# Attention over heads moved to masked 128x128 fp16-half products on TensorE, with projection and router in the same loop

## The chip, the cores and the metric

The kernel runs on one core of one Trainium2 chip. The metric is device time in microseconds (us), the median of three runs. The engines are named PE (TensorE), DVE (VectorE), ACT (ScalarE), POOL (GpSimd) and SP (SyncE, which only issues DMAs here).

## What is computed

One block of a small vision transformer over 8 x 513 tokens of 256 features. A class token stands ahead of 512 image tokens; the attention is not over tokens but over the 16 heads of each single token.

```python
h = einsum('bhid,oi,od->bho', x, tok_weighted_sum, tok_weight)     # x is (8, 512, 256, 4)
h = concatenate([cls_tok, h], axis=1)
# attention: q, k, v are (b, n, 16 heads, 16)
attn_logits = einsum('bnhd,bngd->bnhg', q, k) * C ** -0.5
attn_out = einsum('bnhg,bngd->bnhd', softmax(attn_logits), v)
h = h + transpose(attn_out, (0, 2, 1, 3)).reshape(B, N, C) @ w_out.T + b_out
# router and experts: top 2 of 8, hidden size 512
h = h + moe(layernorm(h))                # silu(z Wg + bg) * (z Wu + bu) @ Wd + bd, weighted
```

The reshape after the transpose mixes 16 tokens of one head into one row of 256, so a row of the projection needs tokens of a whole batch entry. Attention results therefore go through a DRAM tensor (`att_dram`).

## The kernel before

Tokens are cut into 33 tiles of 128 (the last holds the 8 class tokens). There are four stages, each a block of its own with its own semaphores and a barrier between blocks. Inside a stage every engine runs a software pipeline: `pipeline()` calls `step` once a tile, and `at(lag)` gives the tile that is `lag` steps behind. Each engine executes its own instructions strictly in the order written; semaphores join them.

**attend_stage** (33 tiles). PE makes `h` (L467, 8 fp32 products of 256 columns a tile), transposes the normalized rows (L459) and makes q, k and v (L448). The products q*k and prob*v are elementwise and are shared by head: DVE does 7 heads (L524, L550, L564, L575), POOL multiplies for the other 9 (L321, L313), of which DVE sums 3 (L542) and PE sums 6 with identity products (L420). ACT copies, exponentiates (L392) and normalizes. Results go to `att_dram`.

**route_stage** (33 tiles). SP reads rows of `att_dram` back; PE transposes them (L838), projects (L857, L859), DVE adds the residual (L928) and takes statistics (L934), POOL makes the inverse root (L749 to L754), ACT normalizes (L827), PE transposes again and makes the router's logits (L887), and every four tiles DVE picks the top two, PE ranks the tokens (L873 to L878) and POOL scatters the rows, two indirect DMAs a tile (L766), to the experts' places in DRAM (`routed`). In the same stage the gate and up weights of the 8 experts are split in two fp16 halves: DVE takes the largest magnitude (L903), POOL reduces it over partitions (L741, `partition_all_reduce`), ACT and DVE make the halves (L788, L922). The halves of all experts and the fp32 down weights stay in SBUF.

**expert_stage**: 40 steps of 256 rows each. PE transposes fp16 rows (L1226), does 48 fp16 products of 256 columns (L1195 to L1197) and 8 fp32 products (L1206) in a step. **combine_stage** adds both experts' rows and the residual and stores the result.

Of the kernel before, what the change touches and what calls it, by code (L numbers as in the profile page):

```python
# [39 lines left out]
DVE_HEADS, MIXED_HEADS, PE_HEADS = 7, 3, 6  # L40
SUM_HEADS = DVE_HEADS + MIXED_HEADS
# [37 lines left out]
class Chain:  # L79
# [15 lines left out]

def is_cls(ts, ring=RING):

    return isinstance(ts[0], int) and ts[0] * ring + ts[1] == NT - 1


def rows_of(ts, ring=RING):
    return B if is_cls(ts, ring) else P


def at_tile(ts):

    return ts[0] * TRING + ts[1], ts[1], rows_of(ts, TRING)
# [22 lines left out]
def rows_at(ap, start, n):  # L130

    return ap[start:start + n, :] if isinstance(start, int) else ap[bass.ds(start, n), :]


def of_tile(t, n, r):

    return t[0:r, n, :] if isinstance(n, int) else t[0:r, bass.ds(n, 1), :].rearrange("p a c -> p (a c)")


def dyn_row(ap, n):  # L140

    if isinstance(n, int):
        return ap[n]
    return ap[bass.ds(n, 1)].rearrange("a p n -> (a p) n")


def vit_block(nc, x_t, cls, tok_w, tok_ws, w_qkv, b_qkv, w_o, b_o, w_router, w_gu, b_gate, b_up,
              w_down, b_down, ident, upper, table, steps, out):
    with ExitStack() as ctx:
        ctx.enter_context(nc.allow_low_precision("fp16 halves of fp32 values; masks of zeros and ones"))  # L150

        def sb(name, shape, dt=F32):
            return ctx.enter_context(nc.sbuf_tensor(name, shape, dt))

        routed = nc.dram_tensor("routed", [E * REG + TR, ROW], F32, kind="Internal").ap()
        expert_out = nc.dram_tensor("expert_out", [OUT_ROWS, C], F32, kind="Internal").ap()
        att_dram = nc.dram_tensor("att_dram", [B, NH, S + 1, HD], F32, kind="Internal").ap()

        h = sb("h", [P, NT, C])
        banks = [ctx.enter_context(nc.psum_tensor(f"bank{i}", [P, 512], F32)) for i in range(8)]  # L160

        later = dict(
            wo=(sb("wo", [P, KC, C]), w_o),
            bo=(sb("bo", [3, C]), b_o.broadcast_to([3, C])),
            wr=(sb("wr", [P, KC, E]), w_router),
            tab=(sb("tab", [P, T_COLS]), table),
            id32=(sb("id32", [P, P]), ident),
            upper32=(sb("upper32", [P, P]), upper),
            steps_in=(sb("steps_in", [1, NJ + NR]), steps),
            bu=(sb("bu", [P, E * MC]), b_up),  # L170
            bg=(sb("bg", [P, E * MC]), b_gate),
            down=(sb("down", [P, E * MC * C]), w_down),
            bd=(sb("bd", [P, E * C]), b_down.broadcast_to([P, E * C])),
        )
        attend_stage(nc, banks, later, x_t, cls, tok_w, tok_ws, w_qkv, b_qkv, h, att_dram)
        with ExitStack() as experts:
            def expert_sb(name, shape, dt=F32):
                return experts.enter_context(nc.sbuf_tensor(name, shape, dt))

            kept = {name: t for name, (t, _) in later.items()} | dict(  # L180
                gu_hi=expert_sb("gu_hi", [P, E * GU], F16),
                gu_lo=expert_sb("gu_lo", [P, E * GU], F16),
                inv_scale=expert_sb("inv_scale", [P, E]),
                id16=expert_sb("id16", [P, P], F16),
                step_tab=expert_sb("step_tab", [1, 2 * NJ], I32),
                banks=banks,
            )
            route_stage(nc, kept, w_gu, h, att_dram, routed)
            expert_stage(nc, kept, routed, expert_out)
        combine_stage(nc, expert_out, h, out)  # L190


def attend_stage(nc, banks, later, x_t, cls, tok_w, tok_ws, w_qkv, b_qkv, h, att_dram):
# [3 lines left out]
    H_BANK, QK_BANK, V_BANK, Z1T_BANK = banks[0:4]  # L197
    L_BANK, A_BANK = banks[4:6], banks[6:8]
    id32, ident = later["id32"]
    with ExitStack() as ctx:  # L200
# [6 lines left out]
        xs = sb("xs", [P, 2, XC * P])  # L207
        wtok = sb("wtok", [P, XC, C])
        wqkv = sb("wqkv", [P, KC, 3 * C])
        bqkv = sb("bqkv", [3, 3 * C])  # L210
        ones16 = sb("ones16_a", [3, P], BF16)
        half = sb("half", [P, 1])
        stats = sb("stats", [P, RING, 3])
        squares = sb("squares", [P, C])
        rstd = sb("rstd", [P, 2, 3])
        z1 = sb("z1", [P, 2, C])
        z1t = sb("z1t", [P, 2, KC, P])
        qkv = sb("qkv", [P, TRING, 3 * C])
        prod = sb("prod", [P, DVE_HEADS * NH * HD])
        mixed_q = sb("mixed_q", [P, 2, MIXED_HEADS * NH * HD])  # L220
        mixed_v = sb("mixed_v", [P, 2, MIXED_HEADS * NH * HD])
        pq = sb("pq", [P, 2, HD, PE_HEADS * NH])
        pv = sb("pv", [P, 2, NH, PE_HEADS * HD])

        tokw = prod[:, 0:D1 * C].rearrange("p (d c) -> p d c", d=D1)
        tokws = prod[:, D1 * C:(D1 + KC) * C].rearrange("p (k c) -> p k c", k=KC)
        bias_rest = pq[0:3, 0, :, :].rearrange("p d a -> p (d a)")[:, 0:3 * C]
        bias_parts = sb("bias_parts", [3, 3, 3 * C], BF16)
        logits = sb("logits", [P, RING, NH * NH])
        lmax = sb("lmax", [P, NH])  # L230
        prob = sb("prob", [P, 2, NH * NH])
        psums = sb("psums", [P, NH])
        pinv = sb("pinv", [P, RING, NH])
        att = sb("att", [P, TRING, C])

        first_consts, consts, later_consts = sem("first_consts"), sem("consts"), sem("later_consts")
        filled, wtok_ready, bias_split = sem("filled"), sem("wtok_ready"), sem("bias_split_a")
        x_loaded = [sem("x_loaded0"), sem("x_loaded1")]
        cls_loaded, h_done, h_copied = sem("cls_loaded"), sem("h_done"), sem("h_copied")
        stats_done, eps_added, root_done, rstd_done = (sem(n) for n in ("stats_done", "eps_added", "root_done", "rstd_done"))  # L240
        mean_done = sem("mean_done")
        z1_done, z1t_done, z1t_copied = sem("z1_done"), sem("z1t_done"), sem("z1t_copied")
        qkv_done, qkv_copied = sem("qkv_done"), sem("qkv_copied")
        pq_done, pq_summed, logits_gathered, logits_summed = (sem(n) for n in ("pq_done", "pq_summed", "logits_gathered", "logits_summed"))
        logits_done, prob_done = sem("logits_done"), sem("prob_done")
        mixed_q_done, mixed_q_summed, mixed_v_done, mixed_v_summed = (sem(n) for n in ("mixed_q_done", "mixed_q_summed", "mixed_v_done", "mixed_v_summed"))
        values_gathered = sem("values_gathered")
        pv_done, pv_summed, prod_done, att_summed = (sem(n) for n in ("pv_done", "pv_summed", "prod_done", "att_summed"))
        att_done = sem("att_done")
        att_stored = [sem(f"att_stored{s}") for s in range(TRING)]  # L250
        links = {n: sem(f"{n}_link") for n in ("qk", "max", "sum")}

        N_CONSTS = 16 * 3
        block = ctx.enter_context(nc.Block())

        def run(eng, step):
            pipeline(eng, NT, 2, 8, TRING + 6, step, odd=1, ring=TRING)

        @block.sync
        def _(sp):  # L260
            def load(dst, src, s):
                sp.dma_start(dst, src).then_inc(s, 16)

            load(tokw[:, :, :], tok_w.unsqueeze(0).broadcast_to([P, D1, C]), first_consts)
            load(tokws[:, :, :], tok_ws, first_consts)
            for t in range(2):
                load(xs[:, t, :], x_t[t], x_loaded[t])
            load(h[0:B, NT - 1, :], cls.broadcast_to([B, C]), cls_loaded)
            load(id32[:, :], ident, consts)
            load(wqkv[:, :, :], w_qkv, consts)  # L270
            load(bqkv[:, :], b_qkv.broadcast_to([3, 3 * C]), consts)

            def step(at, u, m):
                if (ts := at(-2)) and isinstance(ts[0], int) and at_tile(ts)[0] == 4:
                    for name, (dst, src) in later.items():
                        if name != "id32":
# [324 lines left out]
def route_stage(nc, kept, w_gu, h, att_dram, routed):  # L601
# [7 lines left out]
    with ExitStack() as ctx:  # L609
# [722 lines left out]
```

## Time and profile before

| | |
|---|---|
| median of 3 runs (lowest to highest) | 1257.25 us (1255.96 to 1260.14) |
| span of the profiled execution | 1256.5 us; its own time is not given apart from this span |
| busy: PE, DVE, POOL, ACT | 962.2, 775.1, 684.2, 354.4 us |
| mean granted TensorE clock | 0.834 of 2.4 GHz |

How to read it: the profile records one execution. An engine's busy time is the time in which it had an instruction running; the granted clock is 1.00 at 2.4 GHz and 0.50 at 1.2 GHz. One fp32 product in the code is two matmul records in the trace (an fp32 transpose is one); a fp16 product is one record. Busy shares over the whole span mix four stages with different limits, so each stage is read by itself below.

### The profile page before, as it was taken

The numbers are of one execution on the slowest core, as the hardware profiler recorded it, in microseconds if no ns is written. First come the engines' busy times: TensorE is split into PE (matmuls) and PEld (weight loads), VectorE is DVE, ScalarE is ACT, GpSimd is POOL, SyncE is SP. The second block draws the span as 40 slices with busy tenths as digits, with TensorE's granted clock in tenths as the row PEclk, the third lists the DMA queues.
The fourth block names the chain that finished last, engine by engine and source line by source line (L and its number), as shares of the span: only waits on it lengthen the run. The fifth ranks groups of instructions, "written<-read, shape, count | busy, mean of one in ns | idle before, by whom it ended". The sixth has DMA issues, their size and how long they took to land. (4 is left out here: it accounts for less than half of the span.)

```text
span 1256.5 us, 19345 instructions
## 1 busy us (share of the span) xinstructions
PE 962.2 (77%) x5339; PEld 767.0 (61%) x5340; DVE 775.1 (62%) x1190; ACT 354.4 (28%) x795; POOL 684.2 (54%) x497
## 2 busy tenths in 40 slices
PE   6898888888888877646555555239999999999940
PEld 4667767666677665424433333228888888888830
DVE  2599999999999999974544444513332232332316
ACT  2222222222222221003433333214444444444410
POOL 1799999999999999741344444611212212122110
PEclk9899999999999988765555555559999999999975
DMA  5411111111111100031122222231121111111119
GB/s 188 178 51 39 46 43 42 43 43 43 44 43 42 25 9 6 8 74 51 67 84 85 84 84 85 77 110 52 53 60 51 50 59 51 56 53 54 36 36 366
DMA packets 100889, 83.93 MB, mean 67 GB/s; under 512 B 71975, under 2 KB 80470, under 8 KB 99558
## 3 DMA queue, kind: packets, MB, share of 16 engines
q1 hardware_dynamic: 89622, 62.22, 16.8%
q0 software_dynamic: 6976, 16.89, 3.9%
q10 hardware_dynamic: 4240, 4.20, 0.9%
q8 instruction: 24, 0.39, 0.1%
q14 instruction: 27, 0.22, 0.1%
HBM read 55.62 MB, written 29.74 MB: 68 GB/s over the span
## 5 line engine op out<-in xcount | busy, mean ns | idle before, releaser
L1112 POOL DMA_INDIRECT expert_out<-yw,zg x80 | 78.9, 986 | 309.4 <-ACT yw L1141 297.2
L1173 DVE SCALAR_TENSOR_TENSOR hid<-bank,bu,sg 128x256 f32<-128x256 f32 x160 | 77.4, 484 | 215.4 <-ACT sg L1133 215.4
L1195 PE MATMUL bank<-zt,gu_hi 128*128 128x256 f16 x640 | 175.8, 275 | 1.2 <-ACT zt L1148 1.2
L1196 PE MATMUL bank<-zt,gu_hi 128*128 128x256 f16 x640 | 175.7, 275 | 0.0
L1197 PE MATMUL bank<-zt,gu_lo 128*128 128x256 f16 x640 | 175.6, 274 | 0.0
L420 PE MATMUL bank<-pq,id 128*128 128x192 f32 (+1 forms) x528 | 120.2, 393 | 71.2 <-POOL pq L321 71.2
L1206 PE MATMUL bank<-down,hid 128*128 x640 | 159.9, 383 | 0.0
L420 PEld LDWEIGHTS bank<-pq,id 128*128 128x128 f32 (+1 forms) x528 | 107.5, 229 | 85.3 <-POOL pq L321 67.6
L1133 ACT ACTIVATE sg<-bank,bg,inv_scale 128x256 f32<-128x256 f32 x160 | 90.2, 564 | 180.1 <-PE bank L1197 151.9
L467 PE MATMUL bank<-wtok,xs 128*128 128x256 f32 x512 | 122.0, 393 | 16.0 <-DVE wtok L482 8.9
L564 DVE TENSOR_TENSOR prod<-prob,qkv 128x1792 f32<-128x1792 f32 (+1 forms) x33 | 128.1, 3881 | 0.0
L313 POOL TENSOR_TENSOR pv<-prob,qkv 128x1536 f32<-128x1536 f32 (+1 forms) x33 | 120.7, 3659 | 0.0
L1206 PEld LDWEIGHTS bank<-down,hid 128*128 128x128 f32 x640 | 112.2, 190 | 11.3
L467 PEld LDWEIGHTS bank<-wtok,xs 128*128 128x128 f32 x512 | 99.0, 199 | 29.5 <-DVE wtok L482 8.6
L321 POOL TENSOR_TENSOR pq<-qkv 128x1536 f32<-128x1536 f32 (+1 forms) x33 | 114.7, 3477 | 0.0
L321 POOL TENSOR_TENSOR mixed_q<-qkv 128x768 f32<-128x768 f32 (+1 forms) x33 | 111.7, 3385 | 5.4 <-ACT qkv L359 5.4
L420 PE MATMUL bank<-pv,id 128*128 128x192 f32 (+1 forms) x528 | 98.1, 342 | 12.3 <-POOL pv L313 10.5
L448 PE MATMUL bank<-wqkv,z1t 128*128 128x512 f32 (+2 forms) x264 | 102.6, 511 | 0.0
L420 PEld LDWEIGHTS bank<-pv,id 128*128 128x128 f32 (+1 forms) x528 | 90.3, 196 | 16.6 <-POOL pv L313 11.1
L524 DVE TENSOR_TENSOR prod<-qkv 128x1792 f32<-128x1792 f32 (+1 forms) x33 | 74.7, 2264 | 21.9 <-ACT qkv L359 21.9
L766 POOL DMA_INDIRECT routed<-zx,slot x66 | 68.3, 1035 | 29.8 <-issue 28.9
L313 POOL TENSOR_TENSOR mixed_v<-prob,qkv 128x768 f32<-128x768 f32 (+1 forms) x33 | 70.2, 2127 | 8.5 <-DVE att L542 6.9
(154 smaller groups left out, 1546.2 us busy)
## 6 DMA issues: line engine op xcount, KB each, us to landing
xs<-in_x_t SPq DMA_DIRECT2D x32, 512.0 KB, 3.3
zg<-routed SPq DMA_DIRECT2D x40, 258.0 KB, 2.6
gu_in<-in_w_gu SPq DMA_DIRECT2D x8, 1024.0 KB, 4.8
eo<-expert_out SPq DMA_DIRECT2D x8, 1024.0 KB, 14.2
down<-in_w_down SPq DMA_DIRECT2D x1, 4096.0 KB
att_dram<-att SPq DMA_DIRECT2D x32, 128.0 KB, 3.0
att_rows<-att_dram SPq DMA_DIRECT2D x32, 128.0 KB, 4.6
result<-eo ACTq DMA_DIRECT2D x8, 512.0 KB
```

What stands on the lines that cost most here:

```text
L313: pool.tensor_tensor(dst, p_.unsqueeze(2).broadcast_to(shape), v_.unsqueeze(1).broadcast_to(shape), ALU.mult).then_inc(done, 1)
L321: pool.tensor_tensor(dst, q_.unsqueeze(2).broadcast_to(shape), k_.unsqueeze(1).broadcast_to(shape), ALU.mult).then_inc(done, 1)
L420: last = pe.matmul(bank[0:r, 0:2 * PE_HEADS * NH], id32[0:r, 0:r], products[:, i:i + 2, :].rearrange("p i a -> p (i a)"), start=i == 0, st ...
L448: last = pe.matmul(bank[0:r, 0:hi - lo], z1t[:, s % 2, c, 0:r], wqkv[:, c, lo:hi], start=False, stop=c == KC - 1)
L467: last = pe.matmul(H_BANK[:, 0:C], xs[:, s % 2, c * P:(c + 1) * P], wtok[:, c, :], start=c == 0, stop=c == XC - 1)
L564: dve.tensor_tensor(prod[0:r, :].rearrange("p (h d g) -> p h d g", h=DVE_HEADS, d=HD), p_[:, 0:DVE_HEADS, :].unsqueeze(2).broadcast_to([r, ...
L1112: pool.indirect_dma_start(out=expert_out[:, :], out_offset=bass.IndirectOffsetOnAxis(ap=zg[:, s, t, ROW - 1:ROW].bitcast(U32), axis=0), in ...
L1133: act.activation(sg[:, c, :], GU_BANK[c][:, 0:TR], ACT.Silu, scale=inv_scale[:, bass.ds(e, 1)], bias=bg[:, bass.ds(e * MC + c, 1)]).then_i ...
L1195: pe.matmul(dst, hi, z_hi, start=k == 0, stop=False)
L1196: pe.matmul(dst, hi, z_lo, start=False, stop=False)
L1197: last = pe.matmul(dst, lo, z_hi, start=False, stop=k == KC - 1)
L1206: last = pe.matmul(Y_BANK[t][:, 0:C], hid[:, s % 2, c, t * P:(t + 1) * P], down[:, bass.ds(e * (MC * C) + c * C, C)], start=c == 0, stop=c ...
```

## The change

attend_stage and route_stage become one stage over 17 groups of two tiles (`pair_of(g)`; group 0 is the class tile), in a loop written out on every engine for i from -1 to 18. Iteration i does the attention of group i, makes q, k and v of group i+1, the tokens of group i+2, and the projection of the tiles of `att_tiles(i)`, two tiles three groups behind; transposes and router for `z2_tiles(i)` come one iteration later.

Attention of a group is 32 blocks. A block holds 8 tokens x 16 heads, 128 rows. `qst` and `kst` hold high and low fp16 halves of q and k stacked over 56 rows, 8 of which are mask rows that drive the product of different tokens to a large negative number. PE makes the 128x128 logits of a block with the query stationary (`logits`, L683), DVE takes the row maximum (`largest`, L888, 4 blocks an instruction), splits it in two fp16 rows that a DMA stores into `qst`; then PE makes the logits transposed with the maximum subtracted (`keyed`, L696), ACT exponentiates (L580, 4 blocks an instruction) and PE multiplies the fp32 probabilities, stationary, with v and a column block of ones (`values`, L713, 32 columns), which gives the sums too. DVE divides (`normalize`). The operands of L683 and L696 are read with 32 fp16 elements between columns. `qst`, `kst` and `vb` are filled by DMA, the latter through a DRAM tensor.

The split weights are stored to DRAM and read back in the expert stage, 1.5 MB an expert with the down weights, ahead of steps 0 to 7. The table of steps now counts at least one step for every expert, so that step n never needs a later expert's weights than n. The steps' own products are the same.

The diff, cut to its core; in it, in this order, POOL's loop, PE's functions and the middle of its loop, three pieces of DVE's loop, and SP's loads in the expert stage:

```diff
-DVE_HEADS, MIXED_HEADS, PE_HEADS = 7, 3, 6
+TK, KB = NH // 2, P * 2 // NH
+KA = 2 * KB
+BLK = 4
+NB = KA // BLK
...
-                    keys(ts, SUM_HEADS, PE_HEADS, pq[0:r, s % 2, :, :].rearrange("p d (h g) -> p h g d", h=PE_HEADS), pq_done)
...
+            for i in range(-1, LAST + 2):
+                if i >= 0 and i % 2 == 0 and (e := i // 2) < E:
+                    weight_max(e)
+                if i <= LAST:
+                    for g in routed_in(i - 1):
+                        scatter(g)
+                for n in pair_of(i + 2):
+                    root(n)
+                for n in att_tiles(i):
+                    root2(n)
...
+            def keyed(g, b, x):
...
+                for j in range(1 if g == 0 else BLK):
+                    last = pe.matmul(L_BANK[x % 2][:, j * P:(j + 1) * P], kst[0:MROWS, s, :, b * BLK + j], qst[0:MROWS, s, :, b * BLK + j],
+                                     start=True, stop=True)
...
+            def values(g, b, x):
...
+                    last = pe.matmul(PV_BANK[tau][:, kk * 2 * HD:(kk + 1) * 2 * HD], prob[:, x % PR, j, :], pair, start=True, stop=True)
...
+            def project(n, k_before):
...
+                wait(pe, h2_done, n)
...
+                for n in atts[0:1]:
+                    project(n, k_now)
+                for n in atts[1:]:
+                    transpose_att(n)
+                    project(n, k_now)
+                for b, x in enumerate(todo):
+                    keyed(i, b, x)
+                    if b >= 1:
+                        values(i, b - 1, x - 1)
...
+                if i >= 0 and i % 2 == 0 and (e := i // 2) < E:
+                    weight_size(e)
+                for n in ahead[0:1]:
+                    layer_stats(n)
+                if early:
+                    copy_v(i + 1, 0)
+                for n in ahead[0:1]:
+                    layer_norm(n)
...
+                if i >= 0 and i % 2 == 0 and (e := i // 2) < E:
+                    weight_scale(e)
...
+                for n in atts[0:1]:
+                    residual(n)
...
+                    if isinstance(n, int) and n < E:
+                        load_weights(n)
```

PE's order, one tile of the attend stage before (the names in a row are the tile written, then the tiles read; x8 is eight in a row):

```order
L446 MATMUL bank<-bias_parts,ones_a 128x256
L448 MATMUL bank<-wqkv,z1t 128x256 x2
L459 MATMUL bank<-id,z 128x128 x2
L467 MATMUL bank<-wtok,xs 128x256 x8
L420 MATMUL bank<-pq,id 128x192 x8
L420 MATMUL bank<-pv,id 128x192 x8
```

PE's order now, the middle of a steady iteration, from the last logits to the first values (the projection rows L754 and L756 stand here twice, for the two tiles):

```order
L683 MATMUL bank<-kst,qst 128x128 x8
L746 MATMUL bank<-wtok,xs 128x256 x8
L737 MATMUL bank<-wv,z1t 128x256 x2
L662 MATMUL bank<-id,rows 128x128 x2
L737 MATMUL bank<-wv,z1t 128x256 x2
L746 MATMUL bank<-wtok,xs 128x256 x8
L754 MATMUL bank<-bo_parts,ones 128x256
L756 MATMUL bank<-wo,attt 128x256 x2
L662 MATMUL bank<-id,rows 128x128 x2
L754 MATMUL bank<-bo_parts,ones 128x256
L756 MATMUL bank<-wo,attt 128x256 x2
```

The identity sums are gone; all 64 block products and 32 value products of a group stand in one queue with the tokens, the projections and the router.

POOL's order before, around a weight's reduction in the route stage (ISA rows are the change of POOL's program and the reduction itself):

```order
L741 ISA
L741 ISA gmax<-gmax 128x1 [waits gmax_done]
L766 DMA routed<-zx,slot 35136x258 [waits slot_done,rows_copied,weights_done]
L766 DMA routed<-zx,slot 35136x258
L749 ISA
L749 TENSOR_SCALAR rstd<-mv 128x1 [waits stats2_done,z2_done]
```

POOL's order now in an even iteration from i = 6 on:

```order
L509 ISA
L509 ISA gmax<-gmax 128x1 [waits gmax_done]
L502 DMA routed<-zx,slot 35136x258 [waits rows_copied,slot_done,weights_done]
L502 DMA routed<-zx,slot 35136x258 x7
L483 ISA
L483 TENSOR_SCALAR rstd<-mv 128x1 [waits z1_done,stats_done]
L485 TENSOR_TENSOR rstd<-rstd,half 128x1 [waits eps_added]
```

The eight scatters of a group now stand together between the reduction and the inverse root of the tokens two groups ahead (`root`), where before two scatters stood there.

## Rows read from the trace of the kernel before

**Rows 1.** Windows by stage: us, then PE, PEld, DVE, ACT, POOL busy, clock, DMA share

```profile
0.00:55.60 55.60, 38.20 (x136) 27.58 (x138) 20.53 (x25) 12.17 (x39) 18.89 (x25) 0.91 0.54 197
55.60:555.60 500.00, 414.69 (x1830) 326.42 (x1828) 492.38 (x421) 95.25 (x294) 476.71 (x212) 0.92 0.15 35
555.60:832.00 276.40, 137.55 (x495) 92.46 (x495) 129.44 (x486) 84.97 (x182) 109.77 (x180) 0.51 0.25 86
832.00:1208.00 376.00, 371.67 (x2880) 320.57 (x2880) 111.64 (x239) 161.09 (x279) 76.89 (x78) 0.99 0.17 51
1208.00:1256.50 48.50, 0.14 (x1) 0.00 (x0) 21.10 (x20) 0.91 (x2) 1.97 (x2) 0.54 0.71 260
```

**Rows 2.** Waits: who waited for whom, us in total, times, longest

```profile
PE bank L420 <- POOL pq L321: 71.2, 29, 6.7
```

**Rows 3.** Timeline, PE at full clock: start, us, instruction, count

```profile
23.88 3.62 PE L467 MATMUL bank<-wtok,xs 128*128 128x256 f32 x16
474.08 0.38 PE L459 MATMUL bank<-id,z 128*128 128x128 f32 x2
675.49 0.56 PE L887 MATMUL bank<-wr,z2t 128*128 128x8 f32 x4
957.59 0.61 PE L1226 MATMUL bank<-id,zg 128*128 128x128 f16 x8
```

**Rows 4.** Timeline, PE at half clock (route stage, and the expert stage's start)

```profile
583.87 0.86 PE L887 MATMUL bank<-wr,z2t 128*128 128x8 f32 x4
...
589.43 2.08 PE L859 MATMUL bank<-wo,attt 128*128 128x256 f32 x4
...
835.11 1.03 PE L1226 MATMUL bank<-id,zg 128*128 128x128 f16 x8 [24.00 <-DMA zg<-routed]
```

**Rows 5.** Windows of PE alone: us, busy (records), clock, DMA share, GB/s

```profile
463.00:466.00 3.00, 2.72 (x8) 0.50 0.00 0
467.00:468.00 1.00, 1.00 (x7) 0.81 0.40 42
584.00:596.00 12.00, 12.00 (x43) 0.50 0.17 64
676.00:677.00 1.00, 1.00 (x7) 1.00 0.38 132
677.00:678.00 1.00, 0.59 (x3) 1.00 0.29 107
678.00:679.00 1.00, 0.00 (x0) 1.00 0.07 25
679.00:680.00 1.00, 0.60 (x4) 0.50 0.03 8
```

**Rows 6.** Groups by form, DVE and ACT: busy us, mean ns, idle before

```profile
L512 DVE TENSOR_REDUCE lmax<-logits 128x16 f32<-128x256 f32 x32 | 13.1, 409 | 0.1
L942 DVE SCALAR_TENSOR_TENSOR zx<-z,zx 128x256 f16<-128x256 f32 x32 | 13.1, 410 | 17.9 <-ACT zx L802 17.9
L399 ACT ACTIVATE qkv<-bank 128x512 f32<-128x512 f32 x32 | 19.1, 597 | 161.6 <-PE bank L448 161.6
```

**Rows 7.** Timeline, DVE and POOL around two of the eight weight reductions

```profile
566.33 2.25 DVE L903 TENSOR_REDUCE gmax<-gu_in 128x1 f32<-128x2048 f32 x1
573.59 0.38 POOL L741 PARTITION_ALL_REDUCE gmax<-gmax  x1 [5.65 <-issue]
...
747.21 0.38 POOL L741 PARTITION_ALL_REDUCE gmax<-gmax  x1 [5.89 <-issue]
747.78 1.20 POOL L766 DMA_INDIRECT routed<-zx,slot  x1 [0.20 <-issue]
749.29 0.96 POOL L766 DMA_INDIRECT routed<-zx,slot  x1 [0.30 <-issue]
757.48 0.25 POOL L749 TENSOR_SCALAR rstd<-mv 128x1 f32<-128x1 f32 x1 [7.23 <-issue]
```

**Rows 8.** DMA issues: KB each, median us from issue to landing

```profile
att_dram<-att SPq DMA_DIRECT2D x32, 128.0 KB, 3.0
```

**Rows 9.** Timeline, the last scatter of the route stage on POOL

```profile
822.98 0.85 POOL L766 DMA_INDIRECT routed<-zx,slot  x1 [0.30 <-issue]
```

More of the change, by code:

```diff
@@ L175, in vit_block @@
[L175 to L189, printed above, removed]
@@ L245, in attend_stage @@
[L245 to L250, printed above, removed]
@@ L891, in _, with transpose_att @@
-            run(pe, step)
+                    last = pe.transpose(T2_BANK[:, c * P:c * P + r], z2[0:r, n % ZR, c * P:(c + 1) * P], id32[0:r, 0:r])
+                last.then_inc(t2_done, 1)
+            def transpose_att(n):
+                r = rows_in(n)
+                if n == CLS:
+                    pe.wait_ge(cls_rows_loaded, 16)
+                    src = rows_c[:, :]
+                else:
+                    b = n // TPB
+                    pe.wait_ge(rows_loaded[b % 2], 16 * (b // 2 + 1))
+                    src = rows[:, b % 2, n % TPB, :]
+                wait(pe, t2_copied, t2_order["att", n])
+                for c in range(KC):
+                    last = pe.transpose(T2_BANK[:, c * P:c * P + r], src[:, c * P:(c + 1) * P], id32[0:r, 0:r])
+                last.then_inc(t2_done, 1)
@@ new lines, in make_v, with tokens @@
+            def make_v(g, v):
+                pe.wait_ge(q_split, 2 * g + 2)
+                wait(pe, v_copied, 2 * g + v)
+                for k in range(KC):
+                    last = pe.matmul(QV_BANK[:, v * C:(v + 1) * C], z1t[:, k, v * P:(v + 1) * P], wv[:, k, :], start=k == 0, stop=k == KC - 1)
+                last.then_inc(v_done, 1)
+            def tokens(n):
+                pe.wait_ge(x_loaded[n % XR], 16 * (n // XR + 1))
+                wait(pe, h_copied, n)
+                if n % 2 == 0:
+                    wait(pe, norm_done, through(n // 2 - 2))
+                for c in range(XC):
+                    last = pe.matmul(H_BANK[:, 0:C], xs[:, n % XR, c * P:(c + 1) * P], wtok[:, c, :], start=c == 0, stop=c == XC - 1)
+                last.then_inc(tok_done, 1)
@@ new lines, in route @@
+            def route(unit, y_before, k_before):
+                u = unit[0] // 2
+                pe.wait_ge(t2_copied, t2_order["z2", unit[-1]] + 1)
+                wait(pe, h2_done, y_before)
+                wait(pe, k_split, k_before)
+                wait(pe, rl_read, u)
+                for n in unit:
+                    r = rows_in(n)
+                    at_ = (n % TRING) * E
+                    for c in range(KC):
+                        last = pe.matmul(KY_BANK[0:r, at_:at_ + E], z2t[:, n % 2, c, 0:r], wr[:, c, :], start=c == 0, stop=c == KC - 1)
+                last.then_inc(rl_done, 1)
@@ new lines, in ranking @@
+            def ranking(g):
+                s0, tiles, r = group_of(g)
+                pe.wait_ge(mask_done, g + 1)
+                pe.wait_ge(z1t_copied, through(min(NG - 1, 2 * g + 6)))
+                wait(pe, rank_read, g)
+                pe.matmul(Z1T_BANK[0:r, 0:tiles * E], upper16[0:r, 0:r], mask16[0:r, 0:tiles, :], start=True, stop=tiles == 1)
+                for t in range(1, tiles):
+                    pe.matmul(Z1T_BANK[0:r, t * E:tiles * E], ones16[0:r, 0:r], mask16[0:r, 0:tiles - t, :], start=False, stop=t == tiles - 1)
+                for t in range(tiles):
+                    last = pe.matmul(Z1T_BANK[:, TPB * E:(TPB + 1) * E], ones16[0:r, :], mask16[0:r, t, :], start=t == 0, stop=t == tiles - 1)
+                last.then_inc(rank_done, 1)
```

1424 lines of the change are left out of this document (756 added, 668 removed).

## Prediction

> **What bounds the kernel now.** I read the windows by stage first [rows 1]. The stages have different limits. In the attend stage's steady part (500 us) DVE is busy for 492 us and POOL for 477, PE for 415: the elementwise heads set the pace, and PE waits for POOL's products 29 times, 71.2 us in all [rows 2]. The route stage takes 276 us with no engine half loaded, PE at half clock throughout (0.51). The expert stage is PE's alone (371.7 of 376 us at full clock), and the last 48.5 us are transfers and sums. The change rewrites the first two stages, from 0 to 832 us, and leaves 424.5 us (376.0 + 48.5) almost as they are. So the question is when the expert stage's PE starts: at 832 us now. Everything that the change adds goes to PE, and the work is in the order of one queue.
>
> **PE's prices.** At full clock an fp32 product of 256 columns costs 3.62 / 8 = 0.45 us, a transpose 0.19, an fp32 product with 128x128 weights and few columns 0.56 / 2 = 0.28, and an fp16 128x128 product 0.61 / 8 = 0.08 [rows 3]. At half clock the narrow fp32 one costs between 0.86 / 2 = 0.43 and twice 0.28 = 0.56, I take 0.49; the fp16 one 1.03 / 8 = 0.13; the wide one 0.90, twice 0.45, where the row gives 2.08 / 2 = 1.04 with the tail of the last [rows 4].
>
> **One iteration, two tiles, in three parts.**
> Part 1, logits: 32 fp16 products, 8 transposes, 4 router products, 8 products for q and k. Full clock: 2.6 + 1.5 + 1.1 + 3.6 = 8.8 us; half: 4.2 + 3.0 + 2.0 + 7.2 = 16.4. DVE works against it: a maximum over 512 elements lies between 0.409 us for 256 [rows 6] and 2.25 for 2048 [rows 7], by line 0.67, eight of them 5.4; the six low halves at 0.41 [rows 6] 2.5. These alternate with PE through two banks, so the part ends on PE at about 10 us at full clock, the split maximum about 2.5 later. The transfer of the maximum (3.0 us for a larger one of 64 B pieces [rows 8]) lies under part 2.
> Part 2: 16 token products, 4 for v, 4 transposes, 2 projections of 1.1: 7.2 + 1.8 + 0.8 + 2.2 = 12.0, with waits for copies 13.5. Without the projection (i = 1, 2) 9.3.
> Part 3: 32 fp16 and 32 value products. Full clock 32 x (0.08 + 0.28) = 11.5, half 32 x (0.13 + 0.49) = 19.8, each + 0.8 for the first exponential (0.6 us for 512 elements [rows 6]); the other seven lie under PE.
>
> **What the clock does in part 3** decides most. From 463 us, in the identity sums of 192 columns, PE ran at half clock for three us and was rising at 467; in the route stage it worked 12.0 of 12.0 us from 584 to 596 and stayed at 0.50: that work is narrow products, transposes and one third wide ones, much of it weight loading. And once, at full clock, 1.59 us of such work followed by 1.4 us of idleness ended at 0.50 [rows 5]. Part 3 is more of that kind than any stretch here: four of five of its us are 32-column products behind fp32 weight loads. No row shows the clock held by such work, so I take it that it is lost some 4 us into part 3 and comes back in the middle of part 1, by q and k (256 columns). That gives part 1 12 us, part 3 17.5 us in an iteration that came in at full clock: an odd iteration takes 12 + 13.5 + 17.5 = 43 us.
>
> **The wait that even iterations gain.** In iterations 0 to 14 POOL reduces a weight's maximum, and from 6 on it then issues 8 scatters before `root`. The trace shows what that costs: POOL's `L741` starts 5.65 to 5.89 us after its last operation, whether the maximum was there or not (566.33 + 2.25 = 568.6, started 573.59); this change of program can lie in POOL's idle time now. The way back costs 7.23 us after the last scatter [rows 7], and stands in front of `root`. Scatters take 1.20, then 0.96 + 0.30: 8 make 10.2 us. DVE stands at `layer_norm` for that root; behind it in DVE's queue are the copy of v, the weight's scale, and the first `residual`, on which PE's second `project` waits, and behind that all of part 3. Counted: maximum split at 15, largest weight + 2.3 = 17.3, reduction 0.4, scatters 10.2, way back 7.2, root 0.9: 36.0. DVE's five steps 3.2: 39.2; the second projection, after PE idled since about 27, at half clock 2.1; part 3 at half clock 20.6: 62 us. In i = 4 there are no scatters: 52. In i = 0 and 2 nothing of PE's waits behind the root.
>
> **The sum.** i = 1 and 2: 12 + 9.3 + 17.5 = 39 each, 78. i = 3: 43. i = 4: 52. Five odd ones (5 to 13) 215, five even ones (6 to 14) 310. i = 15 without tokens 36. i = 16, without q, k, v, tokens and weight: 8 + 8 + 20 = 36. Together 770. Ahead of it the masks (two operations over 4096 elements, twice 2.25 x 2 = 9 us of DVE), scales through POOL's reduction and the way back, the first tiles at half clock, and i = 0: 67 us, from my counting of the queues, bounds 55 to 80. Behind it i = 17 and 18: last attention rows out and in, two transfers of over 3.0 us and their waits, 11 us by estimate; five tiles one after the other, each as in the route stage (13 records a tile and 43 in 12.0 us [rows 5] are 3.6 us) with 0.6 for the residual's wait, 21, transposes and router 9, two rounds of choosing 7, the last 10 scatters 13; then as now 9 us from the last scatter (823.8 [rows 9]) to 832: 70 us, bounds 60 to 80. Start of the experts 67 + 770 + 70 = 907, against 832. The first weights (1.5 MB at the last stage's 260 GB/s [rows 1] are 5.8 us) come about 5 us later than PE wants them; the later ones have 9.4 us a step (376 / 40) and are hidden, and if they were not, each late one would cost its lateness up to 7 times. 907 + 5 + 424.5 = 1336.5; the profile's span lies 0.75 below the median, so 1337 us.
>
> **Rivals.**
> (1) The clock is held in part 3, and after a stall it is back in 4 us. For it: the attend stage, 83% busy, ran at 0.92 [rows 1]; PE issues without a gap in part 3. Against: rows 5. Odd 10 + 13.5 + 12.3 = 35.8, even 14.8 + 18.7 + 3.2 + 2.1 + 14 = 52.8, i = 4 42.6; all together 638. 67 + 638 + 70 + 5 + 424.5 = 1204.5: faster by 4%. It decides at 4 us saved of each iteration: at 690 us in the loop the change is even.
> (2) The clock is held while PE works and lost in the stalls only: odd 37.8 (part 1 begins at half clock), even 38.8 + 20.6 = 59.4, together 689: 1256, no change to speak of.
> (3) The block products cost twice what the contiguous ones do, as both operands are read with 64 bytes between columns, while each operand in rows 3 and 4 is contiguous; so nothing here bounds it from above but the doubling that I take, and below it is nothing. 64 x 0.08 = 5.1 us an iteration, 84 in all: 1421 on the forecast, 1289 on (1).
> The Trainium skill, Advanced Engine Details and Errata, SBUF Cachelines, has full rate only for accesses that hit a 16-byte line twice, and names a penalty without a figure otherwise; no run here shows it, and by it (3) would be the case.
>
> **Numbers.** Forecast 0.47, (1) 0.27, (2) 0.10, (3) 0.16. The range reaches from the lower side of (1) to (3) on the forecast, 1195 to 1425. Faster by over 0.3% (what a measurement tells from no change): (1) and a part of (2), 0.31; within 0.3% 0.04; slower 0.65. The forecast alone: 1300 to 1380 by the bounds of its start, end and half-clock price.
>
> **What would show it.** In the profile after: the granted clock in the value products (0.5, or 1.00 for (1)); even iterations some 19 us longer than odd ones, with DVE waiting at the token normalization for POOL's root, and 7 us of POOL before that; L683 and L696 at 0.08 us each at full clock, or 0.16; experts' first product at about 907 us. I am wrong most if part 1 is longer than DVE and PE together make it, or if the start of the loop waits for its many small transfers.

## The result and the profile after

The changed kernel takes 1485.4 us (median of 4 runs, 1478.3 to 1487.0) against 1256.6 (4 runs): ratio 1.181, 95% interval [1.177, 1.184]. Slower, as forecast, but by 229 us where 80 were forecast, and outside the range. The profiled span is 1484.7 us, against 1336.5 in the sum.

Windows of the changed kernel by stage; the columns are those of [rows 1], and the stages are now the start with i = 0, the loop from i = 1 to 16, the rest of the routing, the experts, and the end:

```profile
0.00:65.60 65.60, 31.62 (x122) 25.18 (x123) 27.83 (x63) 7.86 (x19) 7.21 (x22) 0.97 0.65 138
65.60:981.90 916.30, 827.12 (x3316) 613.36 (x3317) 290.61 (x800) 194.84 (x368) 100.21 (x169) 0.64 0.29 70
981.90:1062.40 80.50, 24.89 (x96) 15.62 (x96) 25.70 (x131) 10.25 (x27) 22.33 (x28) 0.50 0.23 76
1062.40:1435.00 372.60, 369.53 (x2875) 319.61 (x2876) 111.58 (x238) 161.55 (x279) 76.84 (x78) 0.99 0.26 87
1435.00:1484.70 49.70, 1.29 (x6) 0.70 (x5) 21.23 (x21) 0.91 (x2) 1.97 (x2) 0.54 0.69 254
```

In the loop PE is busy for 827 of 916 us, DVE for 291: the bound has moved from the elementwise heads to PE's queue. Against the forecast the start is 65.6 (67), the loop 916.3 (770), the rest of the routing 80.5 (70), experts and end 422.3 (429.5 with the late weights). So 146 of the 148 us missing are in the loop; the differences of the other stages cancel nearly.

Windows of an odd iteration (parts 1, 2, 3) and of an even one (parts 1, 2, stall, then projection with part 3):

```profile
399.30:416.40 17.10, 17.10 (x65) 11.23 (x64) 7.36 (x16) 5.29 (x11) 0.00 (x0) 0.64 0.52 125
416.40:429.80 13.40, 12.09 (x55) 9.52 (x54) 7.98 (x39) 2.62 (x6) 2.22 (x6) 1.00 0.61 94
429.80:452.60 22.80, 22.80 (x105) 18.30 (x105) 5.68 (x13) 6.11 (x10) 1.16 (x3) 0.55 0.39 141
578.40:595.30 16.90, 16.90 (x66) 11.41 (x65) 7.31 (x16) 4.25 (x10) 0.00 (x0) 0.69 0.14 24
595.30:606.60 11.30, 10.82 (x50) 8.77 (x49) 4.62 (x8) 1.15 (x3) 5.55 (x7) 1.00 0.49 95
606.60:620.80 14.20, 0.07 (x1) 0.01 (x1) 2.44 (x12) 0.38 (x1) 3.82 (x7) 0.60 0.16 43
620.80:645.90 25.10, 25.08 (x102) 19.55 (x102) 3.52 (x10) 6.11 (x10) 2.44 (x5) 0.50 0.06 13
```

Part 2 is what was forecast (13.4 us, forecast 13.5). Parts 1 and 3 are 5 us longer each (17.1 and 22.8, forecast 12 and 17.5), and PE has no gap in them: its instructions themselves are longer. The clock is lost in part 3 and comes back in part 1, as forecast.

Timeline of PE in the odd iteration (start, us, instruction, count), some rows that answer to [rows 3] and [rows 4]; L683 are the logits, L696 the keyed products, L713 the values (two records each), L721 and L730 make q and k:

```profile
400.13 2.04 PE L683 MATMUL bank<-kst,qst 56*128 56x128 f16 x8
...
406.85 3.76 PE L721 MATMUL bank<-z1t,wqk 128*128 128x256 f32 x8
...
412.50 1.99 PE L730 MATMUL bank<-z1t,wqk 128*128 128x256 f32 x8
414.42 2.03 PE L683 MATMUL bank<-kst,qst 56*128 56x128 f16 x8
...
445.25 1.11 PE L696 MATMUL bank<-qst,kst 58*128 58x128 f16 x4
446.29 1.92 PE L713 MATMUL bank<-vb,prob 128*128 128x32 f32 x8
```

q's four products of 256 columns take 3.76 us, at half clock; k's 1.99, at full. The logits ahead of them and behind them take the same: 2.04 and 2.03 us for 8, 0.255 us each, at either clock. The forecast had 0.08 and 0.13. The values take 1.92 / 4 = 0.48, at half clock (0.49 forecast).

The even iteration's stall, timeline of POOL, DVE and PE (idle time ahead of an instruction and what ended it in brackets):

```profile
599.20 0.38 POOL L509 PARTITION_ALL_REDUCE gmax<-gmax  x1 [41.01 <-DVE gmax L1002]
599.91 1.20 POOL L502 DMA_INDIRECT routed<-zx,slot  x1 [0.33 <-issue]
...
609.00 0.96 POOL L502 DMA_INDIRECT routed<-zx,slot  x1 [0.30 <-issue]
617.19 0.25 POOL L483 TENSOR_SCALAR rstd<-mv 128x1 f32<-128x1 f32 x1 [7.23 <-issue]
...
618.16 0.41 DVE L875 TENSOR_SCALAR z<-h,mv,rstd 128x256 f32<-128x256 f32 x1 [17.68 <-POOL rstd L485]
...
620.82 0.37 PE L754 MATMUL bank<-bo_parts,ones 3*128 3x256 bf16 x1 [14.15 <-issue]
```

and the waits of PE of which this is one (us in total, times, longest):

```profile
PE bank L754 <- issue: 70.3, 6, 14.3
```

This is the chain of the forecast: the change of program ahead of the reduction is hidden in POOL's idle time, eight scatters, 7.23 us of way back, root, DVE's steps, the second projection.

### The profile page after: what moved, and what is told of

Its sections match the earlier page's. It is cut to its first block and busy times, and to the rows that moved or that the text cites. A ratio compares the mean times of both kernels' runs of the same rounds, so it can differ in the third digit from the quotient of the medians.

```text
span 1484.7 us, 20500 instructions
## 1 busy us (share of the span) xinstructions
PE 1254.5 (84%) x6413; PEld 974.5 (66%) x6414; DVE 476.9 (32%) x1251; ACT 375.4 (25%) x695; POOL 208.6 (14%) x299
## 5 line engine op out<-in xcount | busy, mean ns | idle before, releaser
L713 PEld LDWEIGHTS bank<-vb,prob 128*128 128x128 f32 x1026 | 222.3, 322 | 45.8 <-issue 45.8
L713 PE MATMUL bank<-vb,prob 128*128 128x32 f32 x1026 | 236.9, 397 | 0.5 <-ACT prob L580 0.5
L1308 PE MATMUL bank<-zt,gu 128*128 128x256 f16 x640 | 175.3, 274 | 3.1 <-DMA down<-in_w_down 3.1
L1309 PE MATMUL bank<-zt,gu 128*128 128x256 f16 x640 | 175.3, 274 | 0.0
L1310 PE MATMUL bank<-zt,gu 128*128 128x256 f16 x640 | 175.3, 274 | 0.0
L580 ACT ACTIVATE prob<-bank,att_scale 128x512 f32<-128x512 f32 (+1 forms) x129 | 88.4, 685 | 317.8 <-PE bank L696 317.8
L696 PE MATMUL bank<-qst,kst 58*128 58x128 f16 x513 | 139.6, 409 | 0.0
L683 PE MATMUL bank<-kst,qst 56*128 56x128 f16 x513 | 130.7, 408 | 0.2 <-DVE nmx L888 0.2
L746 PEld LDWEIGHTS bank<-wtok,xs 128*128 128x128 f32 x512 | 102.2, 202 | 20.6 <-issue 5.6
L683 PEld LDWEIGHTS bank<-kst,qst 56*128 56x128 f16 x513 | 69.8, 149 | 58.2 <-issue 22.5
L888 DVE TENSOR_REDUCE nmx<-bank 128x4 f32<-128x512 f32 (+1 forms) x129 | 85.6, 684 | 45.8 <-PE bank L683 45.8
L696 PEld LDWEIGHTS bank<-qst,kst 58*128 58x128 f16 x513 | 66.0, 152 | 34.5 <-issue 7.5
L754 PE MATMUL bank<-bo_parts,ones 3*128 3x256 bf16 (+1 forms) x33 | 10.6, 321 | 76.8 <-issue 70.3
L1309 PEld LDWEIGHTS bank<-zt,gu 128*128 x640 | 62.9, 98 | 15.1
## 6 DMA issues: line engine op xcount, KB each, us to landing
eo<-expert_out SPq DMA_DIRECT2D x8, 1024.0 KB, 14.3
```

Of the source, the lines that this page charges most:

```text
L580: act.activation(prob[:, x % PR, :, :].rearrange("p j m -> p (j m)")[:, 0:cols], L_BANK[x % 2][:, 0:cols], ACT.Exp, scale=att_scale[:, :]) ...
L683: last = pe.matmul(L_BANK[x % 2][:, j * P:(j + 1) * P], qst[0:LROWS, s, :, b * BLK + j], kst[0:LROWS, s, :, b * BLK + j], start=True, stop ...
L696: last = pe.matmul(L_BANK[x % 2][:, j * P:(j + 1) * P], kst[0:MROWS, s, :, b * BLK + j], qst[0:MROWS, s, :, b * BLK + j], start=True, stop ...
L713: last = pe.matmul(PV_BANK[tau][:, kk * 2 * HD:(kk + 1) * 2 * HD], prob[:, x % PR, j, :], pair, start=True, stop=True)
L746: last = pe.matmul(H_BANK[:, 0:C], xs[:, n % XR, c * P:(c + 1) * P], wtok[:, c, :], start=c == 0, stop=c == XC - 1)
L888: dve.tensor_reduce(nmx[:, b * BLK:b * BLK + blocks], L_BANK[x % 2][:, 0:blocks * P].rearrange("p (j m) -> p j m", j=blocks), AX.X, ALU.ma ...
```

## Experiments

Ratios are to the kernel before, timed beside each run. e9 was timed once, so its time carries no interval, and only its trace is read.

| run | us | ratio [95%] | what is different from the changed kernel |
|---|---|---|---|
| e1 | 1356.1 | 1.079 [1.076, 1.082] | block operands contiguous; it leaves the attention's own choice of columns out |
| e2 | 1543.7 | 1.225 [1.223, 1.228] | 16 B between columns |
| e3 | 1749.9 | 1.391 [1.389, 1.394] | 8 B between columns |
| e4 | 1416.0 | 1.126 [1.124, 1.129] | roots ahead on POOL |
| e5 | 1610.2 | 1.280 [1.277, 1.283] | e3, maxima turned |
| e6 | 1607.2 | 1.278 [1.275, 1.280] | e5 and e4 |
| e7 | 1286.8 | 1.023 [1.020, 1.025] | fp16 values |
| e8 | 1413.9 | 1.125 [1.122, 1.127] | e6 and e7 |
| e9 | 1498.6 | none | 8 B for k alone |
| e10 | 1412.9 | 1.125 [1.122, 1.129] | e5, 8 stacking transfers |
| e11 | 1329.8 | 1.059 [1.056, 1.061] | e10 and e4 |
| e12 | 1158.8 | 0.923 [0.920, 0.925] | e11 and e7 |

**e1: the operands' stride alone.** L683 is edited, and L696 likewise:

```diff
-  ... qst[0:LROWS, s, :, b * BLK + j], kst[0:LROWS, s, :, b * BLK + j],
+  ... qst[0:LROWS, s, :, :].rearrange("r p k -> r (p k)")[:, (b * BLK + j) * P:(b * BLK + j + 1) * P], (kst likewise)
```

> The changed kernel with one edit: each of the 64 block products of an iteration (both operands of L683 and L696) reads 128 neighbouring columns of the same stacks in place of every 32nd one. It multiplies other columns than the attention needs, so its output is not the attention's; the number, shape and type of the products, and everything else, stays. Theory A (the column step of 64 B costs the time): a product falls from 0.26 us to 0.08 at full and 0.13 at half clock; 64 x (0.26 - 0.105) = 10 us an iteration, 16 of them 160 us, so about 1325 us. Rival B (the product itself is dear, by its fp32 output, its bank changes or its many weight loads): 0.26 us stays, 1485. If DVE's maxima or ScalarE's exponentials take the place of PE in parts 1 and 3, less than 160 comes: 1370.

Measured 1356.1: 129 us less, where 160 were expected. The odd iteration that starts at 350.2, in windows (part 1, part 2, the first 4 us of part 3, the rest) and then in rows of PE's timeline:

```profile
350.20:362.80 12.60, 12.40 (x66) 9.53 (x65) 6.17 (x13) 4.24 (x11) 0.00 (x0) 0.65 0.50 142
362.80:376.30 13.50, 12.38 (x57) 9.47 (x56) 8.90 (x41) 3.67 (x7) 2.25 (x6) 1.00 0.80 105
376.30:380.30 4.00, 3.35 (x38) 3.05 (x37) 1.86 (x5) 1.95 (x3) 1.15 (x3) 0.91 0.17 61
380.30:393.80 13.50, 13.50 (x72) 12.26 (x69) 3.82 (x8) 4.05 (x7) 0.00 (x0) 0.50 0.64 233
```

```profile
377.55 1.05 PE L713 MATMUL bank<-vb,prob 128*128 128x32 f32 x8 [0.65 <-ACT prob L580]
378.53 0.39 PE L696 MATMUL bank<-qst,kst 58*128 58x128 f16 x4
378.86 1.31 PE L713 MATMUL bank<-vb,prob 128*128 128x32 f32 x8
...
385.05 0.60 PE L696 MATMUL bank<-qst,kst 58*128 58x128 f16 x4
385.58 1.91 PE L713 MATMUL bank<-vb,prob 128*128 128x32 f32 x8
```

At full clock four products hold PE for 0.33 us (378.53 to 378.86), 0.08 each; at half for 0.53, 0.13 each; four values take 1.05 and 1.91. The parts are 12.6, 13.5 and 17.5 us: the forecast's 12, 13.5 and 17.5. The clock falls four us into part 3. With the step taken away, the forecast's odd iteration is what runs. PE's groups of the block products in e1 (busy us, mean ns of a record, idle before and what ended it):

```profile
L696 PE MATMUL bank<-qst,kst 58*128 58x128 f16 x513 | 68.2, 283 | 0.0
L683 PE MATMUL bank<-kst,qst 56*128 56x128 f16 x513 | 60.6, 284 | 1.6 <-DVE nmx L888 1.4
```

Together they are 128.8 us, 141.5 less than in the changed kernel (its rows stand below). Some of that comes back as waits: the six stalls take 78.6 us in e1 where they took 70.3, and PE waits 9.6 us for exponentials where it waited 0.5.

**e2 and e3: how the price depends on the step.** The stacks are laid out in KG groups of 32 / KG columns (4 groups in e2, 8 in e3), the stacking transfers are issued group by group:

```diff
-        qst = sb("qst", [MROWS, 2, P, KA], F16)
+        qst = sb("qst", [MROWS, 2, KG, P, KA // KG], F16)
...
+            return a[:, k // (KA // KG), :, k % (KA // KG)]
...
+                for g in range(KG):
+                    load(dst[:, g, :, :].rearrange("d (p t) k -> d p (t k)", p=TK), flat[:, g * 4 * P // KG:(g + 1) * 4 * P // KG], s)
```

> The changed kernel with the two stacks laid out as 4 groups of 8 columns: a block's columns lie 16 B apart and not 64 B, the stacking transfers become 4 of 256 B pieces in place of one of 1 KB pieces, and DVE's low halves four shorter operations each. The computation is the same. Theory A with a price by distance: in between, 0.15 to 0.2 us a product, about 1400 us. Theory A with a line of 16 B, of which each access uses one column (as the Trainium skill has it in Advanced Engine Details and Errata, SBUF Cachelines): 0.26 us stays, 1485 to 1495. Rival B: 0.26 us in this and in the contiguous one.

> The same with 8 groups of 4 columns: a block's columns lie 8 B apart, the stacking transfers are 8 of 128 B pieces. The computation is the same. Theory A with a line of 16 B, two columns of which are now used: the contiguous price, 0.08 to 0.13 us a product, so 1325 us and up to 15 more for the transfers (48 in place of 6 in an iteration, 16 maximum transfers in place of 2, most of them hidden). Price by distance: 0.1 to 0.15. Rival B: 0.26 us stays.

The groups of the block products in the changed kernel, where L683 is the logits and L696 the keyed products:

```profile
L696 PE MATMUL bank<-qst,kst 58*128 58x128 f16 x513 | 139.6, 409 | 0.0
L683 PE MATMUL bank<-kst,qst 56*128 56x128 f16 x513 | 130.7, 408 | 0.2 <-DVE nmx L888 0.2
```

and in e2, with 16 B between columns (keyed L713, logits L700 there):

```profile
L713 PE MATMUL bank<-qst,kst 58*128 58x128 f16 x513 | 141.0, 412 | 26.8 <-DMA qst<-mxs 26.8
L700 PE MATMUL bank<-kst,qst 56*128 56x128 f16 x513 | 132.0, 412 | 5.9 <-DMA kst<-hl 5.9
```

and in e3, with 8 B:

```profile
L713 PE MATMUL bank<-qst,kst 58*128 58x128 f16 x513 | 78.9, 293 | 244.1 <-DMA qst<-mxs 244.1
L700 PE MATMUL bank<-kst,qst 56*128 56x128 f16 x513 | 72.6, 293 | 34.2 <-DMA kst<-hl 21.5 <-DVE nmx L907 12.7
```

64 and 16 B cost the same, 8 B about half. Busy time by product: 0.255 to 0.272 us in the changed kernel, 0.257 to 0.275 in e2, and 0.142 to 0.154 in e3; e1 has 0.118 to 0.133 over both clocks. A price that rises smoothly with the distance falls. So does the one by which 8 B cost as little as contiguous columns. Eight logits of e10 below, which has the 8 B layout too, first at half clock and then at full:

```profile
373.65 1.11 PE L712 MATMUL bank<-kst,qst 56*128 56x128 f16 x8
...
428.64 1.11 PE L712 MATMUL bank<-kst,qst 56*128 56x128 f16 x8
```

That is 0.14 us each at either clock, where contiguous ones cost 0.13 at half and 0.08 at full. The Trainium skill (Advanced Engine Details and Errata, SBUF Cachelines) has lines of 16 B and asks for at least two hits on a line to hide the memory's latency. The trace agrees that the step lies between 16 and 8 B. It doesn't agree that two hits are the full rate: at full clock 8 B still cost 0.14 us against 0.08.

The times went the other way, though, 58 and 265 us up. In e2 PE waits 26.8 us for the maxima, 5.9 for k's stack and 26.7 for attention rows, all transfers. In e3 the products are cheap, and PE waits 244 us for the maxima. They are stored in pieces of 8 B, and their 16 transfers, 10.25 us to issue, stand on SP's queue behind 24 of k's stack that take 16.07.

**e9: which operand.** The layout of e3 for k's stack alone. (A transfer's 0.65 us in the expectation below are read in e6, further down.)

> Only the stack of k has the 8 B layout; q's columns stay 64 B apart. In the logits k is the moving operand and q the weights, in the keyed products it is the other way round. The computation is the same. If the moving operand's reads set the price (about 2.05 ns a column; the weight loads in the changed kernel are short records of 148 ns beside products of 407): logits 0.12 to 0.14 us each, keyed 0.27 as before. If the weight loads set it: logits 0.26, keyed 0.14. The time itself says nothing, since 24 stacking transfers of 0.65 us stand in the queue that issues them.

```profile
L713 PE MATMUL bank<-qst,kst 58*128 58x128 f16 x513 | 131.0, 391 | 44.5 <-DMA qst<-mxs 44.5
L700 PE MATMUL bank<-kst,qst 56*128 56x128 f16 x513 | 74.6, 300 | 8.7 <-DMA kst<-hl 8.2 <-DVE nmx L911 0.4
```

Only the logits, where k moves, became cheap (0.145 us). The keyed ones, with the same k as weights and q moving at 64 B, cost 0.255 where they cost 0.272 in the changed kernel. So the step of the moving operand sets nearly all of the price; what the step of the weights adds is at most the other 0.02 us.

**e4: the stall.** POOL's roots and DVE's scale are moved:

```diff
+                for n in pair_of(i + 2):
+                    root(n)
+                for n in att_tiles(i):
+                    root2(n)
                 if i >= 0 and i % 2 == 0 and (e := i // 2) < E:
                     weight_max(e)
...
-                for n in pair_of(i + 2):
-                    root(n)
```

> The changed kernel with POOL's queue in another order: in each iteration root and root2 stand ahead of the weight maximum and the scatters, and DVE's weight_scale moves to the iteration's end. The computation is the same. Theory C (the stall of 14.5 us in five even iterations and its shorter one in i = 4 come from root standing behind scatters and the change of program): they go, about 75 us less, 1410 us, and the granted clock in those iterations' second part is full. Rival: the second root's wait only moves to the next place where PE waits for DVE, or DVE now waits for the weight maximum at the iteration's end and starts its maxima late: 1470 to 1485.

Measured 1416.0, 69 us less. Even iterations now take 54.5 us, as the odd ones do (55); the second projection behind the tokens of the even iteration at 512 us, on PE's timeline:

```profile
516.17 1.13 PE L756 MATMUL bank<-wo,attt 128*128 128x256 f32 x4
517.99 0.28 PE L754 MATMUL bank<-bo_parts,ones 3*128 3x256 bf16 x1 [0.47 <-ACT attt L555]
518.20 1.13 PE L756 MATMUL bank<-wo,attt 128*128 128x256 f32 x4
```

No wait of 14 us is left, and both projections run at full clock. Theory C is shown: the six stalls of the changed kernel, 70.3 us, are gone, and the gain is of their size. Smaller changes nearly cancel; one of them is a new wait of 6.9 us for a maximum. The two edits, POOL's order and the place of DVE's scale, were not tried one by one.

**e5, e6 and e8: a repair that fails.** The split maxima are turned by PE, so that they are stored in 16 pieces of 1 KB:

```diff
+                for k in range(KA // KG):
+                    last = pe.matmul(flip_bank(g)[0:2 * KG, k * P:(k + 1) * P], mxs[:, :, :].rearrange("p a (g k) -> p k (a g)", g=KG)[:, k, :],
+                                     id16[:, :], start=True, stop=True)
```

> The 8 B layout of e3, but the split maxima are turned by four products with the identity into a bank (16 rows of 512), copied by ScalarE and stored as 16 pieces of 1 KB in place of 2048 pieces of 8 B. Same computation. Theory A (e3's block products were already cheap, 0.14 to 0.15 us, and its 244 us of waits for the maxima's transfer hid that): the waits go and the time comes to that of the contiguous one, 1356, plus 16 x (four turned products 0.5 + more transfers 1) = 24: 1380. Rival: the 48 stacking transfers of 128 B pieces are what is slow, and PE waits for them instead: over 1450.

> e5 and POOL's order of e4 together. Same computation. If the block products' step (A) and the even iterations' stall (C) are separate costs, the gains add: 1380 - 69 = 1311. If they hide each other in part (a faster PE waits longer for the same root), up to 15 us less than that comes with the roots out of the way: 1295. Rival: DVE becomes the bound of part 1 once PE is faster: 1340.

> e6 with e7's edit. From 1311: 170 us less if PE stays the bound, 1140. Since block products and value products are then 64 x 0.13 + 32 x 0.13 = 12.5 us an iteration, DVE's maxima (8 x 0.69) and ScalarE's exponentials (8 x 0.69) come near: if they bound parts 1 and 3, 1180.

All three missed: 1610 (1380 expected), 1607 (1295 to 1340) and 1414 (1140 to 1180). Timeline of the queue that issues transfers (SP), in e6:

```profile
509.35 15.31 SPq L366 DMA_DIRECT2D kst<-hl  x24
524.70 1.43 SPq L366 DMA_DIRECT2D qst<-mxt  x2
```

24 transfers take 15.3 us to issue, 0.64 each, and the maxima stand behind them. PE still waits 181 us for them in e6, 76 more for attention rows behind the same queue. I had counted bytes and pieces, and not the issues. Since PE waits for this queue, taking the root's stall away (e6) gains 3 us and not 69.

**e7: fp16 values.**

```diff
-        prob = sb("prob", [P, PR, BLK, P])
+        prob = sb("prob", [P, PR, BLK, P], F16)
```

and vs, vb and v_dram likewise.

> The changed kernel with probabilities and v kept as fp16 and not fp32, so that the 512 value products are one-pass fp16 ones of 32 columns; rounding only, the rest is the same. Theory B (the clock is lost in part 3 because its work is fp32 products of few columns behind their weight loads, 0.46 us each at half clock): a value product falls to 0.08 to 0.13 us, 32 x 0.35 = 11 us an iteration, 170 in all, 1315 us; and if only those products cost the clock, it is full in part 3 and part 1, another 16 x 5 us, 1240. Rival: the clock depends on any stretch of small products, fp16 too: 0.5 stays in part 3 and 1315 to 1330 is the time.

Measured 1286.8: 199 us less, more than the price alone was expected to give, since a value product falls to 0.07 us and not 0.08 to 0.13. The group of the values, and the windows of part 3 (first 4 us, rest) and of the next part 1:

```profile
L713 PE MATMUL bank<-vb,prob 128*128 128x32 f16 x513 | 36.6, 191 | 9.5 <-ACT prob L580 9.5
```

```profile
453.40:457.40 4.00, 4.00 (x31) 2.46 (x31) 2.13 (x7) 2.06 (x3) 1.12 (x3) 0.77 0.01 4
457.40:464.10 6.70, 6.14 (x45) 3.24 (x43) 3.45 (x7) 3.97 (x7) 0.00 (x0) 0.50 0.46 148
464.10:472.00 7.90, 7.90 (x37) 5.47 (x35) 3.47 (x7) 1.61 (x5) 0.00 (x0) 0.50 0.69 273
```

The clock still falls to half in part 3, with fp16 blocks and fp16 values. So the half of theory B that blames the fp32 values for the clock falls: small products of either type lose it. The 199 us are the products' own price: in the changed kernel they hold PE for 236.9 us, here for 36.6. e4 and e7 together, on the changed kernel's own layout, were not run; by an estimate in which their gains add it would take 1217 us (1416.0 - 198.6).

**e10 to e12: the repair by another way.** q's and k's halves are written once each to memory in 128 B pieces and read back in 1 KB pieces:

```diff
+                load(halves[g % 2, t].rearrange("a p n -> p a n"), hl[:, t, :, :, :].rearrange("p h c n -> p (h c n)").rearrange("p (a n) -> p a n", a=2 * KG), spreads[t])
...
+                        load(tile[at_:at_ + HD, s, :, :, :].rearrange("d q p k -> d q (p k)"),
+                             halves[s, t, part * KG:(part + 1) * KG].rearrange("q (d p) n -> d q (p n)", d=HD), (q_stacked, k_stacked)[t])
```

> e5's layout and turned maxima, with the stacks made by one write of q's and one of k's halves to memory in 128 B pieces and three reads each of 1 KB pieces: 8 transfers an iteration in place of e5's 48. The computation is the same. Theory: e5 and e6 were bound by the queue that issues transfers (24 of them took 15.3 us, 0.64 each), not by the columns' step; then PE's waits for the turned maxima go and the time is near that of the contiguous operands, 1356, plus up to 15: 1356 to 1371. Rival: the small pieces themselves are slow, and waits for k's stack or the maxima remain: over 1420.

> e10 with POOL's order of e4. The computation is the same. From 1365: 69 us less as in e4, 1296; up to 10 less than that, since a faster PE had waited 15 us and not 14 for the root. It would still be behind the kernel before, by 3 per cent, as long as the value products run at half clock at 0.46 us.

> e11 with fp16 probabilities and v of e7. From 1296: e7 took 198 us off at a PE-bound part 3; now block and value products are 32 x 0.13 + 32 x 0.05 = 5.8 us an iteration, under ScalarE's 8 exponentials of 0.69 and their hand-overs, about 8 us, so some 30 of the 198 don't come: 1130 us, faster than the kernel before by 10 per cent. If the clock is held in parts 1 and 3 too, 1100; if the ScalarE to PE hand-over costs over 1.5 us a burst, 1170.

e10 takes 1412.9: 197 us less than e5, and the waits for the maxima are gone, so the issue queue is shown to be e5's cost. (The maxima now also stand ahead of the stacks on that queue; the number of issues and their order were not told apart.) But it is 57 us above e1, where 15 were expected. Groups of e10 on PE (keyed, logits) and the costliest of DVE:

```profile
L732 PE MATMUL bank<-qst,kst 58*128 58x128 f16 x513 | 79.0, 293 | 0.0
L712 PE MATMUL bank<-kst,qst 56*128 56x128 f16 x513 | 72.9, 293 | 20.6 <-DVE nmx L931 15.4 <-DMA kst<-qk_halves 5.2
L922 DVE SCALAR_TENSOR_TENSOR hl<-bank,bqk,hl 128x32 f16<-128x32 f32 x544 | 89.0, 241 | 67.3 <-ACT hl L589 67.3
```

The block products are 23 us dearer than e1's (151.9 against 128.8, the price of 8 B against contiguous); the low halves are 544 short operations, 89.0 us where e1 has 29.8, and PE waits 15 us (1 in e1) for maxima that stand behind them; the start is longer by 6; the turned products hold PE for 7. These make 50 of the 57; the rest stays open.

e11 is 83 us below e10 (1329.8), where e4's order alone had brought 69: e10's six stalls are 79.6 us. The time that was expected, 1296, missed by what e10 had missed. e12 is 171 us below e11 and the fastest: 1158.8 (1130 expected), 7.7% below the kernel before, with fp16 rounding of probabilities and v. Its iterations, odd and even, are 37 to 38 us long.

## Why the prediction was right in direction and wrong in size

- **What bounds the kernel, and where to cut.** Right. Experts and end hardly moved (376.0 + 48.5 [rows 1] against 372.6 + 49.7), and PE's queue sets the new first stage. The first weights came 3.1 us late (5 forecast); the start was 65.6 us (67 forecast).
- **PE's prices.** Transposes, wide products and values measured as forecast. The fp16 block product failed: it was priced from contiguous products [rows 3, 4] at 0.08 and 0.13 us, and measures 0.255 to 0.28 at either clock. This is the mis-sized term. It weighs 129 us by e1, of 148 missing; e9 puts the price on the step of the moving operand.
- **The clock.** Right in the main: in e1 it is lost some four us into part 3 (the window of 0.91, then 0.50), and mostly back by the q and k products, 9 to 15 us into an iteration. In the changed kernel it is back 10 to 17 us into most of them, as the slow logits stand ahead of q and k. In four (i = 3, 9, 12 and 14) it came only with the tokens of part 2, 20 to 23 us in, which the forecast did not have; i = 9 is the longest of the odd ones.
- **The iterations.** In e1 odd ones from i = 5 to 13 are 43.1 to 43.5 us (43 forecast), even ones 60.9 to 63.3 (62). In the changed kernel odd ones are 53.0 to 56.5 and even ones 67.4 to 69.7. The even ones are less above the forecast, since their part 3 was forecast at half clock throughout, 20.6 us, and is 22.8.
- **The even iterations' stall.** Right in its chain and its place, and nearly in its length (PE idle 12.2 to 14.3 us in i = 6 to 14, 12 forecast; 3.3 in i = 4); e4 shows that it costs 69 us.
- **The tail.** 80.5 us, 70 forecast, bound 80. Two waits there (us in total, times, longest) show what the counting left out: ScalarE's write into the ring of rows waits for a scatter, and the copy for which PE waits stands behind it. From the end of the last scatter to the experts' first product it takes 11.7 us; the forecast took 9, where [rows 9] give 832 - 823.8 = 8.2.

```profile
PE bank L648 <- ACT z2t L549: 16.9, 3, 15.8
...
ACT zx L588 <- DMA routed<-zx,slot: 13.8, 1, 13.8
```

- **Rival (3)** named the mechanism that came true. Its price did not: twice the contiguous product, 84 us, where it is three times at full clock and twice at half, because the strided read doesn't depend on the clock. Its 1421 is the sum with a doubling; with 0.26 us for each product the same sum gives 64 x (0.26 - 0.105) x 16 = 159 more than the forecast, 1496, close to the 1485 measured. Even by its own words it was too small: its 84 us double the full-clock price of 0.08 alone, and with the 0.105 between the two clocks a doubling is 64 x 0.105 x 16 = 108, 1445, outside the range. The chance of 0.16 was too low and its upper end, "nothing here bounds it from above but the doubling that I take", was made the end of the range: an unbounded cost was given a bound. The range should have reached to at least a threefold price.
- **Rivals (1) and (2)** fell with the clock. The 4 us an iteration at which (1) puts the even point are 5: (770 - 690) / 16.

The sum again, by e1: 1354.1 of span without the step, against 1336.5. The remaining 17.6 are +15 in the loop (i = 2 and 15 are 5 and 9 us longer than forecast), +11 in the tail, -1 in the start, -7 in experts and end.

## What to carry to other kernels

A product's price holds for the layout from which it was read: when a change makes the moving operand strided, the old price is only a lower bound, and the range stays open upwards if no row shows the new one. A block layout that spares a transfer is paid for at each product that reads it; here some 1000 products paid 129 us for six cheap transfers an iteration. When a layout is repaired, count transfers issued as well as bytes. And look at what stands ahead of a small operation on a queue: eight scatters and a change of program in front of one root cost 69 us.

## What the runs showed of the hardware

- A fp16 product whose moving operand has 128 columns costs 0.255 us and more with 64 or 16 B between columns, at full and at half clock: 2.0 ns a column. With 8 B it is about half of that, 0.14 us, again at either clock. Contiguous it costs 0.08 and 0.13, which follows the clock. It looks like a fixed time for each line of 16 B; that was worked out from these four steps and not tried further.
- fp16 products of 32 columns behind 128x128 weights take 0.29 us for four at half clock; the fp32 ones 1.91.
- SP takes 0.64 us to issue one stacking transfer of 128 B pieces, and 0.61 for one of 1 KB pieces (three in 1.84 in the changed kernel; in e10 three take 1.3 to 2.6).
- A DVE low half of 32 elements takes 241 ns, one of 256 elements 479 ns.
- PE worked without a gap through most of part 3 and of the next part 1 at half clock. In the loops of the changed kernel, e1, e7 and e12 the full clock came back only in products of 256 columns or directly behind them.
